# A selective-scan stage: projections, y and softplus at other states of a step

## What was changed

`ISSUE`, the states at which TensorE issues the ten projection groups, is another list, and within a state TensorE does its projection last instead of first. VectorE finishes y at state 4 instead of 3, and a residual one state after its output projection is issued. ScalarE reads a projection one state after its issue and ahead of the decays, runs softplus at state 6 instead of 4, the middle part at 9 instead of 8, and the normalisation at state 13 of the step before instead of 0. GpSimd's four small pieces of work move one or two states later, and the store of B and C one group later.

```diff
-        ISSUE = (1, 2, 3, 5, 6, 7, 9, 11, 13, 15)
+        ISSUE = (0, 1, 4, 5, 7, 8, 10, 11, 13, 14)
...
-                        if q == 3:
+                        if q == 4:
                             store_bc(i, j + 1)
...
                     for n in range(NST):
+                        add_state(i, *divmod(j * NST + n - BACKLOG, NST))
+                        if not pooled(n):
+                            spread(i, *divmod(j * NST + n + 1 + pooled(n + 1), NST))
                         if n in ISSUE:
...
                                     project_out(i, j - 1, group - PREP, ci)
-                        add_state(i, *divmod(j * NST + n - BACKLOG, NST))
-                        if not pooled(n):
-                            spread(i, *divmod(j * NST + n + 1 + pooled(n + 1), NST))
...
             middle_part(0, 0)
+            normalise(0, 1)
...
                             keep_state(i, *divmod(j * NST + n - 1, NST))
+                        if n - 1 in ISSUE[:PREP]:
+                            keep(i, j + 1, ISSUE.index(n - 1))
                         if not pooled(n + 3):
                             decays(i, *divmod(j * NST + n + 3, NST))
-                        if n == 0:
-                            normalise(i, j + 1)
-                        if n == 4:
+                        if n == 6:
                             softplus(i, j + 1)
-                        if n == 8:
+                        if n == 9:
                             middle_part(i, j + 1)
+                        if n == 13:
+                            normalise(i, j + 2)
                         if pooled(n + 1):
-                            decay_psum(i, j, n + 1, 0)
-                        if n + 1 in ISSUE[:PREP]:
-                            keep(i, j + 1, ISSUE.index(n + 1))
-                        if pooled(n + 1):
-                            decay_psum(i, j, n + 1, 1)
-                            decay_psum(i, j, n + 1, 2)
+                            for k in range(ND):
+                                decay_psum(i, j, n + 1, k)
...
-                    pool.wait_ge(hc_done, at(i, j - 1, NST, RING + 10))
+                    pool.wait_ge(hc_done, at(i, j - 1, NST, RING + 11))
...
-                        if n == 5:
+                        if n == 7:
                             rest_b(i, j + 1)
-                        if n == 6:
+                        if n == 8:
                             add_softplus(i, j + 1)
-                        if n == 9:
+                        if n == 10:
                             low(i, j + 1)
-                        if n == 10:
+                        if n == 11:
                             times_u(i, j + 1)
...
-                        if n == BACKLOG - 1:
+                        if n == BACKLOG:
                             finish_y(i, j - 1)
-                        if n in ISSUE[PREP:]:
-                            residual(i, j - 1, ISSUE.index(n) - PREP)
+                        if n - 1 in ISSUE[PREP:]:
+                            residual(i, j - 1, ISSUE.index(n - 1) - PREP)
```

## The program it belongs to

```python
def step(h, inp):                       # L = H*W positions, 16 states n, 192 channels d
    d_t, x_t, b_t, c_t = inp
    h = jnp.exp(d_t[..., None] * A) * h + (d_t * x_t)[..., None] * b_t[:, None, :]
    y_t = jnp.einsum('bdn,bn->bd', h, c_t)
    return (h, y_t)
...
proj = seq @ W_proj.T + b_proj
x_in, delta, Bm, Cm = ...               # slices of proj
A = -jnp.exp(A_log)
delta = jax.nn.softplus(delta + dt_bias)
y = _selective_scan(x_in, delta, A, Bm, Cm, D)     # adds x_in * D
out = y @ W_out.T + b_out
...
x = x + scan(_gn(x))
```

## The kernel as it stood

| what | value |
|---|---|
| time, median of three runs | 9,999.24 us (9,981.26 to 10,003.23) |
| the profiled execution's own time | 9,994.31 us |
| its span | 9,992.6 us |
| granted TensorE clock, mean of the span | 0.923 |
| first and last y of the scan stage (L1688) | 4,014.7 and 8,749.6 us, 64 steps of 74.0 us |
| busy in 5,400 to 6,400 us | PE 817, DVE 911, ACT 549, POOL 799 us |

### One profiled run, no edit

How to read it: one execution, slowest core, us unless ns; L and a number is a source line. 1 busy time by engine, 2 the same in 40 slices (tenths; PEclk the granted TensorE clock), 3 DMA queues, 4 the chain that set the end, 5 groups by cost and what they waited for, 6 DMA issues and landing times. The chain is left out here.

```text
span 9992.6 us, 127174 instructions
## 1 busy us (share of the span) xinstructions
PE 8306.1 (83%) x37557; PEld 5054.1 (51%) x37557; DVE 7459.1 (75%) x8825; ACT 4684.6 (47%) x9720; POOL 5005.5 (50%) x1965
## 2 busy tenths in 40 slices
PE   7999999996666664888888888888888888889999
PEld 4666666665554552444444444444444444456666
DVE  3555555555999997999999999998999999933333
ACT  1222222224555553555555555555555555534444
POOL 0000000003766664788788787887878878800000
PEclk9999999998888886999999999999989999989999
DMA  5656666563232322222222222222222222234444
GB/s 138 156 143 151 151 146 156 142 151 71 63 82 68 77 77 72 69 72 77 70 70 77 69 73 74 72 76 68 73 76 71 71 75 71 71 108 124 125 119 116
DMA packets 333310, 952.60 MB, mean 95 GB/s; under 512 B 69200, under 2 KB 201200, under 8 KB 310896
## 3 DMA queue, kind: packets, MB, share of 16 engines
q1 hardware_dynamic: 310576, 789.77, 30.9%
q0 software_dynamic: 11264, 77.21, 3.3%
q10 hardware_dynamic: 10752, 77.10, 2.3%
HBM read 778.67 MB, written 165.21 MB: 94 GB/s over the span
## 5 line engine op out<-in xcount | busy, mean ns | idle before, releaser
L1643 POOL TENSOR_TENSOR l_hc<-l_h,l_crep 128x1176 f32<-128x1176 f32 x1024 | 2737.7, 2681 | 896.9 <-DVE l_h L1682 443.3
L433 PE MATMUL l_psum_conv<-l_hi,l_toep 112*128 112x432 f16 (+8 forms) x9600 | 2587.3, 332 | 10.5 <-issue 8.2
L1470 PE MATMUL l_psum_y<-l_hc,l_ident 128*128 128x392 f32 x6168 | 2232.5, 504 | 121.6 <-DVE l_y L1688 119.3
L1682 DVE TENSOR_TENSOR_SCAN l_h<-l_decay,l_state,l_psum_dub 128x392 f32<-128x392 f32 x2016 | 1930.1, 1013 | 22.0
L1470 PEld LDWEIGHTS l_psum_y<-l_hc,l_ident 128*128 128x128 f32 x6168 | 1207.9, 198 | 1040.8 <-issue 274.5
L433 PE MATMUL l_psum_conv<-l_lo,l_toep 112*128 112x416 f16 (+5 forms) x4800 | 1591.6, 332 | 0.0
L912 POOL TENSOR_TENSOR l_acc<-l_acc,l_prod 96x1568 f32<-96x1568 f32 x224 | 1014.3, 4530 | 535.7 <-ACT l_prod L1028 520.2
L1555 ACT ACTIVATE l_decay<-l_delta,l_aneg 128x392 f32<-128x392 f32 x2313 | 1261.4, 610 | 3.2 <-POOL l_delta L1599 2.5
L433 PEld LDWEIGHTS l_psum_conv<-l_hi,l_toep 112*128 112x128 f16 x9600 | 947.6, 99 | 612.8 <-issue 17.4
L1665 DVE TENSOR_TENSOR l_psum_dub<-l_du,l_psum_b 128x1176 f32<-128x1176 f32 x768 | 1064.5, 1386 | 75.8 <-POOL l_du L1604 36.8
L389 POOL DMA_DIRECT2D l_x<-in_x x32 | 16.5, 516 | 1984.4 <-DVEq L648 1929.8
(11 more groups left out here) (227 smaller groups left out, 12468.1 us busy)
## 6 DMA issues: line engine op xcount, KB each, us to landing
l_toep<-taps_l SPq DMA_DIRECT2D x384, 645.8 KB
l_crep<-bc_seq SPq DMA_DIRECT2D x1028, 196.0 KB, 3.4
l_toep<-taps_l SPq DMA_DIRECT2D x384, 173.2 KB
l_brep<-bc_seq SPq DMA_DIRECT2D x514, 98.0 KB, 3.2
l_x<-x SPq DMA_DIRECT2D x132, 294.0 KB, 4.7
x<-l_xo SPq DMA_DIRECT2D x130, 294.0 KB, 3.5
l_x<-in_x POOLq DMA_DIRECT2D x32, 1176.0 KB, 8.4
x<-l_out ACTq DMA_DIRECT2D x32, 1176.0 KB, 8.7
```

The costliest lines, as they stand in the source:

```text
L433: last = mm(CV[j][:, i0 * B:(i0 + n) * B], rows_[:, r * PITCH:r * PITCH + OUT], img[:, p, i0 + d:i0 + d + n, c * B:(c + 1) * B], start=(d ...
L1470: last = mm(Yb[k][:, 0:TS], ident[:], hc[:, n % RING, k, :], start=(n == 0), stop=(n == NST - 1))
L1643: nc.gpsimd.tensor_tensor(hc[:, n % RING], h[:, n % 4], crep[:, q % CRING, n % CN, :].unsqueeze(1).to_broadcast([128, ND, TS]), ALU.mult). ...
L1682: v.tensor_tensor_scan(h[:, n % 4, k, :], decay[:, nth(n) % 4, k, :], Db[:, k, 0:TS], start, ALU.mult, ALU.add).then_inc(h_done, 1)
```

## Expected

VectorE was taken to pace the scan stage's 64 steps; idle of 9.4 us a step against 5.2 gave 270 us more, cut to 215 for overlap: forecast 10,215 us, range 10,060 to 10,330.

## On the chip

Change in run time: +1.4%.

The changed kernel takes 10,137.31 us (median of four runs, 10,131.32 to 10,141.88), the kernel before 9,997.35 us (median of four as well): a ratio of 1.0142, with a 95% interval of 1.0125 to 1.0160. It is 140 us slower. The profiled execution took 10,131.32 us, with a span of 10,129.6 us and a mean granted clock of 0.91.

The account below looks back on a forecast made before the run.

Parts of the forecast that it names:

- Main cause, foreseen: Scan stage, ScalarE state 6: softplus runs ahead of state 7's first pooled decay, which VectorE needs; 6 us a step.
- Its two parts: VectorE's wait for state 7's decay: 4 us from ScalarE's own work, over 2 us from TensorE's late projection 3.
- Second cause, foreseen: TensorE between state 15's sum and y: about 6.5 us idle, then slow matmuls; 1.9 and 0.5 us a step.
- What the change wins, foreseen: VectorE's waits before y and residual, 5.2 us a step: y wait goes, two thirds of residual waits go, about 0.5 left.
- The sum of the idle times of a step: VectorE, scan stage: 0.5 + 6 + 1.9 + 0.5 + 0.5 = 9.4 us a step against 5.2; 270 us more.
- the residual term: VectorE before the residual: about 0.5 us a step of waiting left after the change.
- the term of scan 3: VectorE at scan 3: its wait for its decay, hidden before by y, now shows, 0.5 us a step.
- the drive term: VectorE after scan 4: the spread of state 5 ends 1.9 us late, the next spread 0.5 us late.
- the old idle time: VectorE's idle time in the kernel before, ahead of y and the residual: 5.2 us a step.
- The deduction of 55 us for overlap: Scan stage total: 4.2 us a step, 270 us, taken as 3.4 a step, 215 us, as some will overlap.
- The way to the other side: Scan stage: projection 3 in time, clock holds, idle 4.8 us a step, 9,970 us; faster by over 0.2%: 0.10.

## Review

### Why the prediction was right, and what it sized wrong

The prediction was slower, 10,215 us in a range of 10,060 to 10,330; measured were 10,137 against 9,997 before. Direction and main mechanism held; the loss was put at 215 us and is 140. The kernel is slower because softplus now stands where VectorE waits for what comes behind it on ScalarE: 374 us of new waits in 64 steps.

- *Main cause, foreseen: softplus moved to state 6 of ScalarE stands ahead of the first pooled decay of state 7, and VectorE stalls there 6 us a step.* The stall was 5.8 us a step, against none in the kernel before. With softplus's two passes and two table loads left out the stall was 1.2 us a step, and the kernel took 9,890.7 us, 247 less. The old kernel with this one move alone took 10,113.4 us, 121 more than without it: 199.2 us of new waits at that place, less what the waits before y and the residual shrank by.
- *Its two parts: 4 us from ScalarE's own work, and 2 us because projection 3 comes late to ScalarE.* With y put back at state 3 projection 3 came in time, and the stall was 4.2 us a step; so the late projection made about 1.6 of the 5.8. The reason that the prediction gives for it, TensorE needing 4.6 us for 4.3 at states 4 and 5, failed: 4.6 adds up durations that overlap, and in the traces TensorE starts the same three pieces of work (a spread, a projection, a sum) every 4.1 us at the full clock. With its clock kept up ScalarE still waited 1.5 us a step for projection 3, as against 1.6; with the earlier y it did not wait. What makes it late is that TensorE starts late, behind y. That the size came out is luck.
- *Second cause, foreseen: y one state later leaves TensorE idle for 6.5 us, and it then works at the low clock; 1.9 + 0.5 us a step before the drives of states 5 and 6.* The idle time was 5.4 us, the granted clock behind it 0.50, the matmuls of state 0's sum took 4.26 us instead of 2.1, and VectorE's waits before drives, for the spread B, were 132.8 us or 2.1 a step. With TensorE kept busy by twelve matmuls of no use these waits fell to 13.6 us and the time by 81 us. With y back at state 3 the time fell by 137 us to 10,000 us: that takes the drive waits away and shortens the stall of state 7. The Trainium skill, page TensorE: Matmul & The Clock Gate, section What's actually happening, says that the array's clock falls to 1.2 GHz by default when TensorE has been idle, and rises with activity; the granted clock of 0.50 behind the idle time and of 1.00 in the busy stretch agree.
- *What the change wins, foreseen: the wait before y goes altogether and two thirds of the wait before the residual.* It was more: 228.7 and 109.2 us before, 4.4 and none within the stage after. The prediction puts y 7 us later in VectorE's order; scan 3 and drive 4, which it now follows, are 2.87 + 1.39 = 4.3 us, and that was enough.
- *The sum of the idle times of a step: 0.5 left before the residual, 6 for the stall, 1.9 + 0.5 before the drives and 0.5 for scan 3's wait for its decay, 9.4 us against 5.2, 270 us more.* The waits named by the trace are 8.1 us a step (521.5 / 64) against 5.5 (351.7 / 64). Too high were the residual term (measured none), the term of scan 3 (6.6 us in 7 steps, 0.1 a step; with TensorE kept busy it came up, 0.8 us in 58 steps), and the drive term by 0.3. Too low was the old idle time, by 0.3, mostly because the small waits for the spread (13.8 us) had been left out. Together that is 1.6 us a step, 100 of the 270 us. Another 30 us lie between the 170 us of waits and the 140 us of time: VectorE's busy time was 26 us less, for the greater part for a reason that isn't traced. The deduction of 55 us for overlap had no row behind it; it happened to lead the right way.
- *The way to the other side, projection 3 in time and the clock held, 9,970 us,* did not happen: ScalarE waited 1.6 us a step for projection 3, and the clock fell in the idle time. With y at state 3, where projection 3 was in time and the drive waits were 15.6 us, the kernel took 10,000.0 us.

In the Trainium skill, page ScalarE: Activation LUTs, section What ACT_TABLE_LOAD costs, a switch to another table set is put at about 2.66 us, 1.28 for the load and 1.38 for a drain. The load agrees with the trace (1.28 us), the drain does not: the load began 0.02 us after the instruction ahead of it had ended, and the next one 0.02 us after the load, so a switch cost 1.3 us. The measurement decides here; by the page's figure the stall, with two switches in it, would have been, as an estimate, 2.7 us longer.

Moving softplus behind the pooled decays won only 76 us (10,060.9 us), since it then delays the read of projection 4, for which TensorE waits 3.4 us and falls to the low clock; a drive waits 4.1 us in place of the scan. With both, softplus there and y at state 3, the kernel took 9,839.0 us, 1.5% below the kernel before. So the other moves of the change are worth having together (which of them takes the residual waits away was not separated): what made it slower is where softplus and y were put. Whether a place exists at which softplus costs nothing in this order was not tried; at state 4 of the order before, no scan waited for a decay.

### What to carry to other kernels

A long block on a half-idle engine costs what stands behind it: before moving one, list what that engine must deliver in the next few microseconds and to whom. Here 4.9 us of ScalarE in state 6 cost VectorE 4.6 us a step ahead of the pooled decays (5.8 us of stall with them, 1.2 without) and 4.1 us behind them. Taking a wait away by doing the work later also moves the wait of whoever needs the result; if that is TensorE, count the low clock after the idle time too (here 4.26 us in place of 2.1 for six matmuls, after 5.4 us idle). And the durations of a timeline overlap: what an engine needs for several instructions is read from start to start (4.1 us here), not by adding them (4.6).

### What the runs showed of the hardware

- More work made the program faster: twelve matmuls of no use (4.11 us) in TensorE's idle time saved 81 us in 64 steps, since the six behind them took 2.21 instead of 4.26 us.
- An idle time of TensorE alone doesn't tell whether the clock falls. In one trace (the kernel with softplus left out) the same 2.01 us of idle time was followed by six matmuls of 2.15 us at a granted clock of 1.00 and, a step later, by six of 3.44 us at 0.60:

```profile
5999.72 0.34 PE L1463 MATMUL l_psum_b<-l_bcs,l_sel 128*128 128x392 bf16 x1 [2.01 <-DVE l_psum_dub L1664]
5999.89 2.15 PE L1440 MATMUL l_psum_p<-l_xn,l_wu 128*128 128x392 f32 x6
...
6072.32 0.34 PE L1463 MATMUL l_psum_b<-l_bcs,l_sel 128*128 128x392 bf16 x1 [2.01 <-DVE l_psum_dub L1664]
6072.50 3.44 PE L1440 MATMUL l_psum_p<-l_xn,l_wu 128*128 128x392 f32 x6
```

- With Exp and Ln in turn there was a table load each way in every step, 1.28 us each, with 0.02 us around it.
